# The fixed part of the training input goes into the PSUM bank by an identity product on TensorE

## The diff under test

In sweeps 0 to 3, TensorE puts `zb` (both forms, 256 columns) into columns 0 to 255 of bank 0 by a product with the identity, between the two products of `ds`; the two correction products of the next sweep are then accumulated on it. VectorE's addition of bank and `zb` into `zh` is gone. In sweeps 1 to 4, tanh on ScalarE and VectorE's product of (tanh + 1) and input read the bank. ScalarE waits for the correction products instead of for VectorE's addition, and for VectorE's `d` of the sweep before, which reads the last tanh. TensorE also waits for `sm`, the second of the two gate products, ahead of the second product group of `y`. The product that follows the identity in the bank (columns 384 to 511) no longer starts a new accumulation in sweeps 0 to 3.

```diff
-                tdve += ([(q, "z", k)] if k else []) + [(q, n, k) for n in ("st", "sm")]
+                tdve += [(q, n, k) for n in ("st", "sm")]
...
                         _, q, _, k = r
-                        src = zh if k else zb
-                        wait(act, t_dve, (q, "z", k) if k else (q, "zb"), before if q else s)
-                        act.activation(th[:, :, :], src[:, :, :], ACT.Tanh).then_inc(t_act.sem, 1)
+                        if k:
+                            wait(act, t_pe, (q, "zc", k), before if q else s)
+                            wait(act, t_dve, (q, "d", k - 1), before if q else s)
+                        else:
+                            wait(act, t_dve, (q, "zb"), before if q else s)
+                        src = PS[:, 0, 0:2 * P].rearrange("p (a n) -> p a n", a=2) if k else zb[:, :, :]
+                        act.activation(th[:, :, :], src, ACT.Tanh).then_inc(t_act.sem, 1)
...
-                src = zh if k else zb
+                src = [PS[:, 0, i * P:(i + 1) * P] if k else zb[:, i, :] for i in range(2)]
...
                 elif name == "zc":
 
+                    wait(dve, t_act, (q, "th", k), trip)
                     if k:
                         wait(dve, t_pe, (q, "zc", k), trip)
-                        on("sm", k - 1)
-                        done(dve.tensor_tensor(zh[:, :, :], PS[:, 0, 0:2 * P].rearrange("p (a n) -> p a n", a=2),
-                                               zb[:, :, :], ALU.add))
-                    wait(dve, t_act, (q, "th", k), trip)
-                    on("z", k) if k else on("zb")
+                    else:
+                        on("zb")
                     for i in range(2):
-                        done(dve.scalar_tensor_tensor(sl[:, i, :], th[:, i, :], 1.0, src[:, i, :], ALU.add, ALU.mult))
+                        done(dve.scalar_tensor_tensor(sl[:, i, :], th[:, i, :], 1.0, src[i], ALU.add, ALU.mult))
...
-                    mm(ps(0, 0), dzo, g1[:, :], start=True, stop=True)
-                    mm(ps(0, 1), g1[:, :], dzo, start=True, stop=True).then_inc(t_pe.sem, 1)
+                    mm(ps(0, 0), dzo, g1[:, :], start=False, stop=True)
+                    mm(ps(0, 1), g1[:, :], dzo, start=False, stop=True).then_inc(t_pe.sem, 1)
...
                     ins.then_inc(t_pe.sem, 1)
+                    on("sm", k)
                     ins = mm(ps(0, 2), s_t, ST_W2, start=True, stop=not k)
...
                     on("dym", k)
-                    mm(ps(0, 3), dyt, ST_W2T, start=True, stop=False)
+                    more = k + 1 < SWEEPS
+                    if more:
+                        mm(PS[:, 0, 0:2 * P], ident[:, :], zb[:, :, :].rearrange("p a n -> p (a n)"), start=True, stop=False)
+                    mm(ps(0, 3), dyt, ST_W2T, start=not more, stop=False)
```

## The computation

```python
x = L0_attn_x                      # (2, 1024, 128) float32
xn = _layernorm(x)
x = x + _L0_attn_ref(xn, ...) + _L0_ffn_ref(xn, ...)
...
def _L0_attn_ref(x, W_Q, W_KV, W1, b1, W2, b2):
    def _mlp(params, h):
        W1, b1, W2, b2 = params
        return jax.nn.silu(h @ W1 + b1) @ W2 + b2
    k, v = jnp.split(x @ W_KV, 2, axis=-1)          # then positions first
    def loss_fn(params, k_t, v_t):
        return jnp.mean((_mlp(params, k_t) - v_t) ** 2)
    def step(params, kvt):                          # one position of both sequences
        g = jax.grad(loss_fn)(params, *kvt)
        return tuple(p - LR * gp for p, gp in zip(params, g)), None
    params, _ = jax.lax.scan(step, (W1, b1, W2, b2), (k, v))
    return _mlp(params, x @ W_Q)
```

## Baseline

| what | us |
|---|---|
| median of 3 runs | 1439.7 |
| the profiled execution itself | 1437.16 |
| its span in the profile | 1435.4 |
| TensorE products busy, whole span | 1304.8 (91%) |
| VectorE busy, whole span | 1082.8 (75%) |
| ScalarE busy, whole span | 762.2 (53%) |
| line 1813, one training product of 128x128 by 128x128, `g` by `grc`, mean of an instruction | 0.296 |

### Its profile

How to read it: one execution, slowest core, us unless ns; L and a number is a source line. 1 busy time by engine, 2 the same in 40 slices (tenths; PEclk the granted TensorE clock), 3 DMA queues, 4 the chain that set the end, 5 groups by cost and what they waited for, 6 DMA issues and landing times.

```text
span 1435.4 us, 26486 instructions
## 1 busy us (share of the span) xinstructions
PE 1304.8 (91%) x8834; PEld 990.0 (69%) x8834; DVE 1082.8 (75%) x3370; ACT 762.2 (53%) x1645; POOL 328.3 (23%) x451
## 2 busy tenths in 40 slices
PE   4179999999999999988997699999999999999996
PEld 2157776767677777665665566778888888888775
DVE  4688988888898989645326876787778787787766
ACT  3325464646455555544432465566666666666663
POOL 4001010111111110100003356532211233333372
PEclk9579999999999999999997899999999999999999
DMA  2000000000000000010000310202210112220011
GB/s 101 0 1 1 1 1 1 1 1 1 1 1 1 1 1 2 1 45 1 0 0 1 89 63 25 77 1 60 60 52 28 41 60 60 60 60 9 8 44 46
DMA packets 39553, 36.20 MB, mean 25 GB/s; under 512 B 2304, under 2 KB 38144, under 8 KB 39168
## 3 DMA queue, kind: packets, MB, share of 16 engines
q1 hardware_dynamic: 37376, 30.36, 7.0%
q0 software_dynamic: 2048, 4.20, 1.0%
HBM read 26.17 MB, written 8.39 MB: 24 GB/s over the span
## 4 chain that ended last, share of the span: by engine, by line
PE 48%; DVE 6%; POOL 4%; issue 3%; ACT 1%; POOLq 0%; DVEq 0%; ACTq 0%
PE PS L2190 8%; PE PS L2176 8%; PE PS L2117 5%; PE PS L2168 4%; PE PS L2169 4%; PE PS L2203 3%; PE PS L2210 3%; PE PS L2247 3%; PE PS L2137 2%; PE PS L1813 2%; POOL by_expert L917 2%; PE PS L2218 1%; PE PS L2257 1%; POOL KB L947 1%; PE PS L2018 1%
## 5 line engine op out<-in xcount | busy, mean ns | idle before, releaser
L1041 ACT ACTIVATE pe_<-PS 128x512 f32<-128x512 f32 (+3 forms) x384 | 176.0, 488 | 152.8 <-PE PS L2018 151.4
L1108 ACT ACTIVATE PN<-PS,NM 128x128 f32<-128x128 f32 (+7 forms) x256 | 189.2, 740 | 73.1 <-DVE NM L1726 42.8
L1726 DVE CUSTOM_DVE_ANT_0 PS<-PS,mask_row 128x128 f32<-128x128 f32 (+7 forms) x256 | 194.0, 765 | 44.1 <-PE PS L2169 42.0
L2176 PE MATMUL PS<-ident,PN 128*128 128x128 f32 x1152 | 177.2, 276 | 12.9 <-DVE pe_ L1734 8.5
L2176 PEld LDWEIGHTS PS<-ident,PN 128*128 128x128 f32 x1152 | 136.2, 142 | 51.8 <-issue 31.3
L2168 PE MATMUL PS<-KA,QA 128*128 128x512 f32 (+3 forms) x384 | 157.7, 411 | 9.0 <-ACT PN L1108 5.7
L1998 PE MATMUL PS<-kta,qta 128*128 128x512 f32 (+3 forms) x384 | 146.0, 411 | 7.3 <-DVE tmqs L1427 2.4
L2018 PE MATMUL PS<-qtb,kta 128*128 128x512 f32 (+3 forms) x384 | 136.3, 385 | 1.0 <-ACT pe_ L1041 0.9
L860 POOL TENSOR_SCALAR_AFFINE_SELECT pe_<-pe_ 128x512 f32<-128x512 f32 x64 | 40.6, 635 | 407.6 <-ACT pe_ L1041 407.6
L2169 PE MATMUL PS<-KB,QA 128*128 128x512 f32 (+3 forms) x384 | 128.7, 348 | 0.0
L1427 DVE CUSTOM_DVE_ANT_0 PS<-PS,W 128x128 f32<-128x128 f32 (+3 forms) x256 | 124.7, 496 | 3.6 <-PE PS L1998 2.3
(11 more groups left out here) (291 smaller groups left out, 2902.7 us busy)
## 6 DMA issues: line engine op xcount, KB each, us to landing
W<-w SPq DMA_DIRECT2D x40, 384.0 KB, 4.1
W<-by_expert SPq DMA_DIRECT2D x10, 256.0 KB, 4.7
expert_out<-YS SPq DMA_DIRECT2D x10, 256.0 KB, 2.3
W<-w SPq DMA_DIRECT2D x1, 2508.0 KB, 10.7
by_expert<-WOZ SPq DMA_DIRECT2D x2, 1024.0 KB, 6.8
W<-w SPq DMA_DIRECT2D x1, 1536.0 KB, 5.9
X<-x SPq DMA_DIRECT2D x2, 512.0 KB, 4.8
out<-X SPq DMA_DIRECT2D x2, 512.0 KB, 3.2
```

The costliest lines, as they stand in the source:

```text
L1041: act.activation(pe_[:, h, n % 2, 0:w], PS[:, 4 + h % 2, 0:w], ACT.Exp, scale=HD0 ** -0.5)\
L1108: act.activation(prob_rows(u, r), scores_of(u), ACT.Exp, bias=NM[:, u:u + 1], scale=-1.0, accum_out=SM[:, r % 2, u:u + 1]).then_inc(score_ ...
L1726: dve.tensor_tensor_reduce(scores_of(u), scores_of(u), mask_row[:, S - w:S], -HD1 ** -0.5, -MASKED, ALU.add, ALU.min, NM[:, u:u + 1]).then ...
L2176: ins = pe.transpose(PS[:, ring_bank[item, r], (j - 4 * k) * P:(j - 4 * k + 1) * P], prob_rows(u, r)[:, j * P:(j + 1) * P], ident[:, :])
```

## A guess before measuring

The prediction took VectorE as the tighter engine in the training stage, TensorE close behind. Relief of 0.3 plus 0.25 us against 0.45 us gave 0.1 us a sweep, 6 us in all: 1434 us, range 1415 to 1454 us.

## Timing with the edit

New time over old: 1.0056, so slower.

The changed kernel took 1447.46 us (median of 9 runs, 1443.84 to 1448.1), the kernel before 1438.43 us (median of 10): 9.0 us more, ratio 1.0056 with a 95% interval of 1.0046 to 1.0066. The change made it slower. Its profiled execution took 1446.32 us, with a span of 1444.5 us.

The account below looks back on a forecast made before the run.

Parts of the forecast that it names:

- The price of the product: Training stage, TensorE between the error and the way back: a 256-column product adds about 0.45 us, 29 us in all.
- the relief on TensorE's side: Training sweeps: TensorE regains at most its wait for the gate product, 0.33 us each, 21 us in 64; entered as 0.3.
- The part that vanishes in TensorE's waits for VectorE: Training sweeps: most of the rest of the product's 0.45 us vanishes as VectorE runs ahead; entered as 0.25 us.
- the relief of 0.55 us: Per training sweep: 0.3 plus 0.25 us of relief, set against 0.45 us of price, net gain 0.1 us.
- VectorE is the tighter engine: Training stage: VectorE, 88% busy and also waiting for tanh, is tighter; its load falls about 0.7 us a sweep.
- VectorE's wait for tanh: Training sweeps: VectorE stands still 0.48 us each for tanh; an estimated 0.3 us goes as tanh starts earlier.
- The opposite case named in the forecast: TensorE, 98% busy, is the limit: 29 us come back only by about 10, about 1458 us; chance of slower 0.38.

## Looking back

### Why the prediction was wrong

The forecast was 1434 us, faster by about 6 us (range 1415 to 1454 us); measured were 1447.5 us, slower by 9.0 us. The main cause: the product that was added to TensorE costs more than the addition removed from VectorE gives back. Added alone to the kernel before, the product cost 19.4 us (1458.0 us); the change without the product, the fixed part of the input left out, gained 10.5 us (1428.1 us); the difference, 8.9 us, is the measured loss.

- **The price of the product was sized well as work.** The forecast took 0.45 us each, 29 us in 64 products. In the trace a product pushes its successor on TensorE back by about as much (0.44 us in a sweep from the middle of the training). It depends on the columns: with 128 columns in place of 256, half of the fixed part left out, the kernel took 1436.3 us.
- **The step that failed is the relief on TensorE's side.** The forecast credited 0.3 us per sweep, some 20 us, from TensorE's wait for the gate product (VectorE's product of (tanh + 1) and input), which the trace gave as 15.6 us in 48 sweeps. That row is of the weight loader and counts time in which TensorE's products are still at work: with the identity product left out and the addition gone, 12.3 us of it still stood. What TensorE won at the product that reads the gate product, taken from the starts of the instructions around it, was 4.8 us in the whole training in the changed kernel and 5.2 us without the identity product: 0.08 us a sweep in place of 0.3. In a sweep from the middle the gate product comes 0.84 us earlier, measured against the attention's weighted sum, and only 0.11 us of that arrives, because that sum stands just ahead in the order and keeps TensorE busy. All the gain of the removal together, with tanh's head start, is 10.5 us, 0.16 us a sweep.
- **The part that vanishes in TensorE's waits for VectorE was credited too high as well.** The forecast let 0.25 us per sweep, 16 us in all, disappear. The product alone, with the addition still on VectorE, lost about 9.5 us of its 29 us in that way, 0.15 us each. The sum did not follow its own text here: with 0.33 us won at the gate product only 0.12 us of the 0.45 us were left to vanish, and the relief of 0.55 us exceeded the whole price. With 0.16 and 0.15 us of relief against 0.45 us the loss is 0.14 us a sweep, 9 us in 64.
- **"VectorE is the tighter engine" was wrong as a guide to gain.** It was 88% busy, and the change took 2.5 us of work off it in a turn of 66.94 us. Without the product on TensorE that shortened the turn by only 1.05 us; the product alone lengthened it by 2.31 us. VectorE's wait for tanh, of which the forecast expected 0.3 us a sweep to go, fell from 23.2 to 17.1 us in 48 sweeps, by 0.13 us each. Neither engine alone sets the pace, but in this stage a microsecond on TensorE weighs more: 19.4 us of 29 us were paid, against 10.5 us gained for 26 us of additions.
- **The opposite case named in the forecast was half right.** It said that if TensorE is the limit, 29 us come back by only about 10 and the time is 1458 us. The product alone measured that, but the case spoke of the whole change, in which 20 of the 29 us came back: it did not add what the removal still gives.

The Trainium skill, on its page "Perfetto Trace Analysis", section "Identifying the Most-Contended Engine", says that the busy share of matmuls is no good measure of how close TensorE is to its limit. This trace agrees: in one turn of the loop TensorE was shown at 97.5% (65.25 of 66.94 us) before the change, and yet a third of the product's time was absorbed when it was added alone. But that was not spare capacity to give away; two thirds were paid.

### What to carry to other kernels

Where engines work through one fixed order, taking work off one engine pays only as far as its earlier results find the other one waiting. Before crediting a wait of TensorE, do not take it from the idle time of its weight loader; look at the distance of starts around the product that waits, and at what stands just ahead of it in the order. Price both halves of a move by themselves, the work added alone and the work removed alone; here they added up to within 0.1 us. The product with the identity, which only carries an operand into the bank, was paid here by its columns.

### What was not expected of the hardware

Tanh over 128x256 took 0.384 us (median of 64) when it read the PSUM bank, against 0.416 us from SBUF in the kernel before. VectorE's gate product was no slower from the bank: in the changed kernel its median is 284 ns from the bank and 285 ns from SBUF. The Trainium skill says in "Advanced Engine Details and Errata", section "The Read-Write Bubble", that ScalarE is closer to PSUM and VectorE closer to SBUF; the tanh here agrees, and VectorE's gate product shows no difference.
